# Norm counts' square roots moved from the chain of scalars into three matrices' scales

### Which function is being tuned?

```python
def _ln(x, g, b):
    mu = jnp.mean(x, axis=-1, keepdims=True)
    var = jnp.var(x, axis=-1, keepdims=True)
    return (x - mu) * jax.lax.rsqrt(var + EPS) * g + b

def _cma(x1, x2, ln1_g, ln1_b, ln2_g, ln2_b, Wq, bq, Wk, bk, Wv, bv, Wo, bo):
    e = Wq.shape[1]
    scale = e ** (-0.5)
    x1n = _ln(x1, ln1_g, ln1_b)
    x2n = _ln(x2, ln2_g, ln2_b)
    q = x1n @ Wq + bq
    k = x2n @ Wk + bk
    v = x2n @ Wv + bv
    attn = jax.nn.softmax(jnp.einsum('bqe,bke->bqk', q, k) * scale, axis=-1)
    ctx = jnp.einsum('bqk,bke->bqe', attn, v)
    return ctx @ Wo + bo

out_a = _cma(text, audio, ...)
out_v = _cma(text, video, ...)
output = out_a + out_v + text
residual = output
output = _ln(output, ln_g, ln_b) @ fc_W + fc_b
return output + residual
```

### What was edited?

The chain of scalars gives (n var + n eps)^-0.5 = rstd / sqrt(n) directly as `rstd`, where n is the norm's number of columns, 256 or 128; the multiplication by sqrt(n) is dropped, and the offset is taken from 1/sqrt(n) in place of 1. The normalised x, context and y are so smaller by sqrt(n). The scales of M (sqrt(256) sqrt(128)), o (sqrt(128)) and f (sqrt(256)) make up for it: M's scale was there already, o's and f's high part becomes a copy with a scale on ScalarE, and their low part a `scalar_tensor_tensor` in place of a `tensor_tensor` on VectorE. The chain of the last y keeps five operations: its power is multiplied by 1/sqrt(n). One memset of constants less is made at the start.

```diff
+    O_SCALE, F_SCALE = float(P) ** 0.5, float(DT) ** 0.5
+    M_SCALE = SCALE * O_SCALE * F_SCALE
...
                 pool.memset(counts_eps[:, rows], EPS * n)
-                pool.memset(counts_root[:, rows], float(n) ** 0.5)
-            pool.memset(one[:, :], 1.0)
+                pool.memset(unit[:, rows], float(n) ** -0.5)
...
-                add, root = counts_eps[:, cols], counts_root[:, cols]
+                add = counts_eps[:, cols]
                 if after > 6 and k == y_chain(PAIRS - 1):
                     pool.wait_ge(last_mv_done, 1)
-                    squares, mean, add, root = last_mv[:, :, 1], last_mv[:, :, 0], eps[:, :], one[:, 0:2]
+                    squares, mean, add = last_mv[:, :, 1], last_mv[:, :, 0], eps[:, :]
...
                 pool.wait_ge(var_done, k + 1)
-                pool.tensor_tensor(power[:, w, cols], var_eps[:, w, cols], minus_half[:, cols], ALU.pow).then_inc(power_done, 1)
-                pool.wait_ge(power_done, k + 1)
-                pool.tensor_tensor(rstd[:, r, cols], power[:, w, cols], root, ALU.mult).then_inc(rstd_done, 1)
+                if k == y_chain(PAIRS - 1):
+                    pool.tensor_tensor(power[:, :], var_eps[:, w, cols], minus_half[:, cols], ALU.pow).then_inc(power_done, 1)
+                    pool.wait_ge(power_done, 1)
+                    pool.tensor_tensor(rstd[:, r, cols], power[:, :], unit[:, cols], ALU.mult).then_inc(rstd_done, 1)
+                else:
+                    pool.tensor_tensor(rstd[:, r, cols], var_eps[:, w, cols], minus_half[:, cols], ALU.pow).then_inc(rstd_done, 1)
...
-                pool.tensor_tensor(offset[:, r, cols], one[:, cols], mean_rstd[:, w, cols], ALU.subtract).then_inc(norm_ready, 1)
+                pool.tensor_tensor(offset[:, r, cols], unit[:, cols], mean_rstd[:, w, cols], ALU.subtract).then_inc(norm_ready, 1)
...
-                act.activation(flat(m_hi), bank_m[:, :], ACT.Copy, scale=SCALE).then_inc(hi_made, 1)
+                act.activation(flat(m_hi), bank_m[:, :], ACT.Copy, scale=M_SCALE).then_inc(hi_made, 1)
...
-                act.activation(flat(o_hi), bank_o[:, :], ACT.Copy).then_inc(hi_made, 1)
+                act.activation(flat(o_hi), bank_o[:, :], ACT.Copy, scale=O_SCALE).then_inc(hi_made, 1)
...
-                act.activation(flat(f_hi), flat(f2), ACT.Copy).then_inc(hi_made, 1)
+                act.activation(flat(f_hi), flat(f2), ACT.Copy, scale=F_SCALE).then_inc(hi_made, 1)
...
-                dve.tensor_tensor(flat(o_lo), bank_o[:, :], flat(o_hi).bitcast(FP32), ALU.subtract).then_inc(lo_made, 1)
+                dve.scalar_tensor_tensor(flat(o_lo), bank_o[:, :], O_SCALE, flat(o_hi).bitcast(FP32),
+                                         ALU.mult, ALU.subtract).then_inc(lo_made, 1)
...
-                dve.tensor_tensor(flat(f_lo), flat(f2), flat(f_hi).bitcast(FP32), ALU.subtract).then_inc(lo_made, 1)
+                dve.scalar_tensor_tensor(flat(f_lo), flat(f2), F_SCALE, flat(f_hi).bitcast(FP32),
+                                         ALU.mult, ALU.subtract).then_inc(lo_made, 1)
```

More of the change, by code:

```diff
@@ L84, in xattn_kernel @@
         counts_eps = sb("counts_eps", [P, 8])
-        counts_root = sb("counts_root", [P, 8])
-        one = sb("one", [P, 8])
+        unit = sb("unit", [P, 8])
         cols = sb("cols", [P, 2 * NORMS + BIASES])
@@ L127, in xattn_kernel @@
         var_eps = sb("var_eps", [P, 2, 8])
-        power = sb("power", [P, 2, 8])
+        power = sb("power", [P, 2])
         mean_rstd = sb("mean_rstd", [P, 2, 8])
@@ L575, in make_m_lo @@
                 dve.wait_ge(hi_made, 1)
-                dve.scalar_tensor_tensor(flat(m_lo), bank_m[:, :], SCALE, flat(m_hi).bitcast(FP32),
+                dve.scalar_tensor_tensor(flat(m_lo), bank_m[:, :], M_SCALE, flat(m_hi).bitcast(FP32),
                                          ALU.mult, ALU.subtract).then_inc(lo_made, 1)
```

### Where does the old version spend its time?

One profiled execution on the slowest core, in us unless ns is written; L12 is line 12 of the kernel. 1 busy time (PEld: TensorE's weight loads), 2 busy tenths in 40 slices (PEclk: granted clock), 3 DMA queues, 4 the chain that ended last, 5 costly groups with the idle time before them and its releaser, 6 DMA issues.

```text
span 260.7 us, 6739 instructions
## 1 busy us (share of the span) xinstructions
PE 250.8 (96%) x2134; PEld 245.0 (94%) x2134; DVE 218.3 (84%) x415; ACT 201.2 (77%) x566; POOL 174.2 (67%) x359
## 2 busy tenths in 40 slices
PE   7699879999999999999999999999999999999995
PEld 7577879999999999999999999999999999999884
DVE  3576987888888999888888899988888889776784
ACT  3576788888888888988888888898888888887741
POOL 1598997677667767767766776777876776633240
PEclk9999999999999999999999999999999999999999
DMA  6975464566655566566655565556665543332104
GB/s 176 325 197 175 113 171 118 147 202 205 189 176 173 170 173 176 167 197 202 203 178 180 164 186 167 181 166 201 205 201 177 170 151 113 121 116 90 44 1 160
DMA packets 58501, 43.19 MB, mean 166 GB/s; under 512 B 4705, under 2 KB 54625, under 8 KB 58466
## 3 DMA queue, kind: packets, MB, share of 16 engines
q1 hardware_dynamic: 58466, 42.77, 54.5%
HBM read 26.49 MB, written 16.25 MB: 164 GB/s over the span
## 4 chain that ended last, share of the span: by engine, by line
PE 83%; POOL 7%; DVE 4%; DMA 2%; issue 1%; ACT 1%; SPq 1%; DVEq 0%; POOLq 0%
PE bank_s L898 10%; PE bank_ac L938 10%; PE bank_u L953 5%; PE bank_y L973 5%; PE bank_y L968 5%; PE bank_y L969 5%; PE bank_u L954 5%; PE bank_u L958 5%; PE bank_pT L829 5%; PE bank_xT L912 5%; PE bank_f L880 5%; PE bank_f L868 5%; PE bank_f L867 5%; PE bank_ac L850 5%; POOL cn L358 3%; POOL power L343 2%
## 5 line engine op out<-in xcount | busy, mean ns | idle before, releaser
L358 POOL TENSOR_SCALAR cn<-raw,rstd,offset 128x128 f32<-128x128 f32 x128 | 56.4, 459 | 3.2
L343 POOL TENSOR_TENSOR power<-var_eps,minus_half 128x8 f32<-128x8 f32 (+2 forms) x37 | 54.3, 1468 | 2.9
L366 POOL TENSOR_TENSOR attn<-exps,inv_sum 128x512 f32<-128x512 f32 x31 | 32.3, 1043 | 35.5 <-DVE inv_sum L620 35.5
L466 ACT ACTIVATE exps<-bank_s,neg_max 128x128 f32<-128x128 f32 x128 | 45.1, 373 | 1.0 <-DVE neg_max L604 1.0
L431 ACT ACTIVATE yT_hi<-bank_ac 128x512 fp32r<-128x512 f32 x28 | 16.7, 597 | 31.1 <-PE bank_ac L850 31.1
L453 ACT ACTIVATE xn<-x_ring,offset,rstd 128x256 f32<-128x256 f32 x64 | 35.1, 606 | 3.2 <-POOL offset L349 3.2
L480 ACT ACTIVATE yn<-y,offset,rstd 128x256 f32<-128x256 f32 x63 | 35.1, 622 | 2.3 <-POOL offset L349 2.3
L953 PE MATMUL bank_u<-xT_hi,m_hi 128*128 128x256 f32 x128 | 35.9, 303 | 0.0
L938 PE MATMUL bank_ac<-attnT,cn 128*128 128x128 f32 x256 | 34.0, 276 | 0.4 <-ACT attnT L441 0.4
L954 PE MATMUL bank_u<-xT_hi,m_lo 128*128 128x256 f32 x128 | 33.2, 281 | 0.0
L731 DVE TENSOR_TENSOR xT_lo<-bank_xT,xT_hi 128x512 fp32r<-128x512 f32 x32 | 22.1, 691 | 12.7 <-ACT xT_hi L436 12.6
(11 more groups left out here) (154 smaller groups left out, 705.2 us busy)
## 6 DMA issues: line engine op xcount, KB each, us to landing
x_ring<-in_x SPq DMA_DIRECT2D x32, 256.0 KB, 2.8
out<-result SPq DMA_DIRECT2D x31, 256.0 KB, 3.3
scratch<-turned SPq DMA_DIRECT2D x30, 256.0 KB, 2.1
mixed<-scratch SPq DMA_DIRECT2D x120, 64.0 KB, 2.8
raw<-in_ctx SPq DMA_DIRECT2D x32, 128.0 KB, 2.8
raw<-in_fside SPq DMA_DIRECT2D x32, 128.0 KB, 3.2
wq<-in_Wq SPq DMA_DIRECT2D x2, 256.0 KB, 3.1
wkv<-in_Wkv SPq DMA_DIRECT2D x2, 256.0 KB, 5.1
```

The source lines that it names most:

```text
L343: pool.tensor_tensor(power[:, w, cols], var_eps[:, w, cols], minus_half[:, cols], ALU.pow).then_inc(power_done, 1)
L358: last = pool.tensor_scalar(cn[:, p % CN_RING, a, b, :], raw[:, r, a, b, :], rstd[:, r, i:i + 1], offset[:, r, i:i + 1], ALU.mult, ALU.add)
L466: last = act.activation(exps[:, w, i, :], bank_s[:, i * P:(i + 1) * P], ACT.Exp, bias=neg_max[:, w, i:i + 1], accum_out=exp_sum[:, w, i:i ...
```

### How long did it take before?

| what | value |
|---|---|
| median of 3 runs | 262.42 us (262.21 to 262.6) |
| the profiled execution | 262.48 us, its span 260.7 us |
| TensorE busy | 250.8 us, 96% |
| VectorE busy | 218.3 us, 84% |
| ScalarE busy | 201.2 us, 77% |
| GpSimd busy | 174.2 us, 67%, 359 instructions |
| GpSimd waiting for VectorE's inverted sums | 35.5 us in 29 waits |
| GpSimd's power operation, L343 | 37 times, 1468 ns in the mean |
| chain that ended last | TensorE 83%, GpSimd 7%, VectorE 4% |
| granted clock of TensorE | 1.0 throughout |

### What happened to the run time?

The kernel now needs 1.0% more time.

The kernel with the change takes 264.96 us (median of 6, 264.45 to 265.37) against 262.34 us before (6 runs): a ratio of 1.010, 95% interval 1.0085 to 1.0115. It is slower by 2.6 us where 0.7 us less was forecast. The profiled execution took 264.92 us, with a span of 262.8 us.

The account below looks back on a forecast made before the run. TensorE was taken to bound the body, so only the filling could gain: 0.44 us from two chains plus 0.28 us from a third made 0.72 us, for a forecast of 261.7 us, range 261.3 to 262.3.

Parts of the forecast that it names:

- TensorE is the limit in the body: Body: TensorE 96% busy, a pair of batches every 7.26 us, no wait on GpSimd, which is only 67% busy.
- Gain can come only from the filling of the pipeline: Gain only before TensorE's last large wait, 1.08 us for attn, ending at 38.84 us; 0.72 us together.
- two chains ahead of the first scores: Filling: normalised x 0.28 us sooner, normalised context 0.56 us sooner; TensorE's transposes gain about 0.44 us.
- a third ahead of the second attn: Filling, after the second attn by the prediction's wording, ahead of the 38.84 us start: the shorter chain counts whole, 0.28 us.
- the scaled copies and the subtractions with a scale: Added work on ScalarE and VectorE: costs nothing measurable; scaled VectorE form 0.68 us, ScalarE copies about 0.6 us either way.
- way to no change: Filling: GpSimd passes stretch beside VectorE work by 0.43 us, first shift absorbed elsewhere, giving 262.5 us; within 0.2% given 0.35.
- The slower outcome: Whole kernel: the change makes it slower; chance 0.05, against 0.60 for faster by over 0.2%.

Follow-up runs that it names:

- a second form: Changed kernel with 32 bytes ahead of o_hi and 32 behind f_lo, putting o, f and xT to yT back but not M: 262.28 us, ratio 1.0017 to the kernel before.

### Why was the prediction wrong?

**The main cause.** The kernel became 2.6 us slower because the change put one small constant in place of two and made a scratch tensor smaller, and with it moved the tensors laid out behind them in SBUF, the operands of TensorE's matmuls among them: o and f by 32 bytes; the split x (its high and low part), the attention weights, acT and yT by 64. The changed kernel with unused tensors put in so that all lies where it lay took 262.35 us against 264.96, its instructions and values being the change's. The old kernel with two unused 32-byte tensors ahead of and behind o and f took 264.83 us against 262.1 for itself. The bank_f matmuls (high part of f with high part of yT) show it: a median of 276 ns in the kernels with the old places, 280 to 283 ns in all others.

Which of the moved tensors carry the cost is not settled. With the operand M left where the change put it, with the incoming x, the normalised contexts and y 32 bytes above their old places, and with o, f and all from the split x on in theirs, the changed kernel took 262.28 us. With the split x then moved by 32 bytes and everything behind it by 64, it took 265.25 us, so something from there on matters. Putting acT and yT alone back was not enough (264.42 us), nor was putting o and f alone back with the split x, acT and yT 448 bytes above their old places (264.89 us). The runs don't show that the place of o and f matters at all.

**What bounds the kernel.** The prediction said that TensorE is the limit in the body, with periods of 7.26 us and no wait on GpSimd. That was right, and it is why the loss counts whole: 24 matmuls a period, on bank_y and bank_f, slowed from 2.74 us (1.38 + 1.36) to 2.85 (1.43 + 1.42), made the period 7.36 us, and 26 periods made 2.61 us.

**The step that failed** is "Gain can come only from the filling of the pipeline", which took the body as left alone by the change. It looked at the body's instructions, waits and values, and not at where their operands would lie; what the runs showed in its place is 0.10 us more in each period. Freed GpSimd time did go into its wait for VectorE's inverted sums, 45.7 us after against 35.5, without any effect on the period.

**The filling.** The prediction added 0.44 us, from two chains ahead of the first scores, to 0.28 us, from a third ahead of the second attn: 0.72 us. In the trace TensorE's transposes of attn began at 38.17 us in place of 38.84, 0.67 us earlier: 0.39 us from the first scores (31.12 against 31.51 at the attn before) and 0.28 us from the third chain. The sum fits these two traces.

As a gain of the whole kernel it failed, and this is a second step. With the places put back, the changed kernel stood at 1.0017 (0.9993 to 1.0041) of the kernel before, and at 1.0017 (0.9999 to 1.0035) in a second form, where 0.72 us less is 0.9973. The median of the spans was 260.2 and 260.15 us in these two forms against 260.3 before, so the 0.72 us was worth 0.1 to 0.15 us of span. Outside the span it is 2.1 us for the change (261.81 - 259.7 with the places put back) against 1.8 before (262.48 - 260.7), a term of 0.3 us that the sum didn't have; what takes it was not traced.

Why so little of the 0.67 us is left is open too. Part of it may be chance in one pair of traces: the profiled execution of the kernel before had a span of 260.7 us, 0.4 above the median of 19 others, and that of the change 262.8, at its median of 262.85. And the filling differs from execution to execution: the matmuls on the key and value weights, which wait for a DMA, began between 7.96 and 9.17 us in the eight traces.

**What the added work costs.** The prediction priced the scaled copies and the subtractions with a scale at nothing. That held: o_lo took 0.68 us in both forms, and ScalarE's copy to o_hi 0.60 us with and without the scale.

**The other side.** The prediction's way to no change was that cn passes stretch beside VectorE's work and cost 0.43 us, with 0.28 us still gained; it gave 262.5 us for that, where 262.42 + 0.43 - 0.28 makes 262.57. The four passes in question did take 2.28 us in place of 2.18, without a loss in the filling. The slower outcome, to which it gave 0.05, came by a way that it did not name.

### What carries over to other kernels?

A change in the size of any small tensor moves all tensors that are laid out behind it, and on an engine that is 96% busy this alone was worth 1%, more than the change was about. Before a small gain or loss is put down to the instructions, run the new kernel with unused tensors that hold the old places, and the old kernel with shifted ones; both together take only a few lines. Compare the durations of instructions that the change doesn't touch: a steady 276 against 280 to 283 ns, with no wait and the same clock, pointed here away from the order of the work, and the runs with pads confirmed it.

### What did the runs show of the hardware?

The fp32r matmuls of 128 x 256 on bank_f come 113 ns apart or about 118 to 120 (1.36 us against 1.42 to 1.44 for twelve), depending on shifts of 32 or 64 bytes in the layout of SBUF, at a granted clock of 1.0. In the kernel before, the bank_f matmuls of the high parts took 276 ns at the least, in the median and at the most. Their weight loads took 188 ns in the median before and 189 in the change, so the durations don't tell which of the two operands is slowed.

The Trainium skill (SBUF — State Buffer, section Who interferes with whom) gives TensorE two independent SBUF read ports, one for the moving operand and one for the weights, and has it wait on no other engine. The traces show no wait of TensorE from 50 to 230 us, before or after, and so far agree. That does not make its rate the same in every layout: moving the split x by 32 bytes and everything behind it by 64, with o and f untouched, took the kernel from 262.28 to 265.25 us. Which access gets in the way of which, if any does, was not shown.

It is not a matter of a matmul's own operands only. The operands of the bank_u matmuls (M and the split x) had the same places in the change and in the change with acT and yT put back, yet the fastest of them took 276 ns there and 281 in the change:

```profile
L959 PE MATMUL bank_u<-xT_hi,m_lo x96: 281/281/281, 55.7 to 226.0; 128*128 128x256 f32 x96
```

is the change, and with acT and yT put back it is

```profile
L960 PE MATMUL bank_u<-xT_hi,m_lo x96: 276/280/285, 56.0 to 225.7; 128*128 128x256 f32 x96
```

Between these two kernels only acT, yT, the normalised y and the results moved, so what other instructions, or other engines, read and write in the same period seems to have a part in it. Which they are stays open.
